# A recurrent-attention and MLP kernel on one core: the first score block, VectorE's last halves and the last output pieces are put elsewhere

## The edit

1. TensorE runs score block 0 of the next step ahead of output projection 2, right behind the last query projection, and no longer ahead of score block 1. ScalarE's program keeps its order of elements; the call for block 0 only moves into `projections`.
2. On VectorE the decay of the last query head comes before the low part of the last query. The accumulation of output projection 2 moves from the end of the projections to behind the decay of score block 0.
3. In the last group `finish` of output tile 2 leaves its place at the projections and runs beside that of tile 3, in the following step; for batch 2 both run on GpSimd in the last step.
4. The last batch's output is made in six pieces (two halves, two full tiles, two halves) in the place of eight halves, each with a PSUM bank of its own. Its inputs are loaded right behind the store of tile 1 of batch 2.

```diff
--- before.py
+++ after.py
@@ -175,8 +175,8 @@
         def st_bank(n):
             return bank[7] if is_first(n) else bank[3]
 
-        tail_ps = [[bank[5], bank[0], bank[4], bank[1]], [bank[2], bank[6], bank[7], bank[5]]]
-        TAIL = [(half, u) for half in (1, 0) for u in range(KT)]
+        tail_ps = [bank[5], bank[0], bank[4], bank[1], bank[2], bank[6]]
+        TAIL = [(0, slice(HALF, S)), (1, slice(HALF, S)), (2, slice(0, S)), (3, slice(0, S)), (0, slice(0, HALF)), (1, slice(0, HALF))]
 
         def tail_in(u):
 
@@ -452,16 +452,16 @@
                     if not (final and b >= NB - 2):
                         load_xn(n + 1, (b + 2) % NB)
                     if final and b < NB - 1:
-                        if b == NB - 2:
-                            load_tail(0)
-                        for u in range(1, KT):
-                            store_fin(b, u)
-                            if b < NB - 2:
+                        store_fin(b, 1)
+                        if b < NB - 2:
+                            load_fin(b + 1, 0)
+                            for u in range(2, KT):
+                                store_fin(b, u)
                                 load_fin(b + 1, u - 1)
-                            else:
+                            load_fin(b + 1, KT - 1)
+                        else:
+                            for u in range(KT):
                                 load_tail(u)
-                        if b < NB - 2:
-                            load_fin(b + 1, KT - 1)
 
             def load_tail(u):
                 tokens = slice((NB - 1) * S, NB * S)
@@ -471,10 +471,12 @@
                 sp.dma_start(tail_in(u)[:, 1, :], g_dram[u, :, tokens]).then_inc(tail_ld[u], 16)
 
             def last_stores():
-                for k, (half, u) in enumerate(TAIL):
+                for k, (u, cols) in enumerate(TAIL):
+                    if k in (2, 3):
+                        store_fin(NB - 2, k)
                     sp.wait_ge(tail_d, k + 1)
-                    sp.dma_start(out[u, :, bass.ts((NB - 1) * 2 + half, HALF)],
-                                 tail_in(u)[:, 0, bass.ts(half, HALF)]).then_inc(tail_stored, 16)
+                    sp.dma_start(out[u, :, (NB - 1) * S + cols.start:(NB - 1) * S + cols.stop],
+                                 tail_in(u)[:, 0, cols]).then_inc(tail_stored, 16)
 
             load_xn(0, 1)
             store_gates(3)
@@ -702,6 +704,7 @@
                 for other in beside.get("state", ()):
                     other()
                 st_round(n)
+                decayed_round(n, SC)
 
             def o_round(n, i):
                 act.wait_ge(d_used, n * NEL + SC + ODONE[i] + 1)
@@ -734,7 +737,7 @@
                 if start:
                     beside = {r: [lambda h=h: ow_split_hi(g, h) for h in hs] for r, hs in ((0, (0, 1, 2)), (1, (3,)))}
                 projections(n + 1, beside)
-                for t in range(HEAD):
+                for t in range(1, HEAD):
                     decayed_round(n + 1, SC + t)
 
             first = (NB - 1) * MT
@@ -1030,8 +1033,9 @@
                         q_decay_head(n, r - 2)
                     for other in after.get(r, ()):
                         other()
+                dve.wait_ge(qk_sum, n * QK + QK)
+                q_decay_head(n, HG - 1)
                 qk_rest(n, QK - 1)
-                q_decay_head(n, HG - 1)
 
             def decay_block(n, t):
                 j, h0, nh, i0, ni = BLOCKS[t]
@@ -1069,11 +1073,11 @@
 
             def tail_piece(k):
 
-                half, u = TAIL[k]
-                b, cols = NB - 1, bass.ts(half, HALF)
+                u, cols = TAIL[k]
+                b, width = NB - 1, cols.stop - cols.start
                 x, gate = tail_in(u)[:, 0, cols], tail_in(u)[:, 1, cols]
                 dve.wait_ge(tail_out, k + 1)
-                dve.tensor_tensor(acc[:, b, u, cols], tail_ps[k // KT][u][:, 0:HALF], acc[:, b, u, cols],
+                dve.tensor_tensor(acc[:, b, u, cols], tail_ps[k][:, 0:width], acc[:, b, u, cols],
                                   ALU.add).then_inc(tail_acc, 1)
                 dve.wait_ge(tail_ld[u], 32)
                 dve.wait_ge(tail_acc, k + 1)
@@ -1084,7 +1088,7 @@
             def step(n, g, b, start=False, edge=False, final=False, last=False):
                 def collect(u):
                     accumulate(n, g, b, u)
-                    if final and u < KT - 1:
+                    if final and u < KT - 2:
                         finish(n, b, u)
 
                 for t in range(HEAD, NBL):
@@ -1099,25 +1103,27 @@
                     rotate(n + 1, 0)
                 for i in range(2, NOT):
                     o_rest(n, i)
-                if final and not start:
-                    finish(n - 1, b - 1, KT - 1)
-                if edge:
-                    aw_split_lo(g + 1, 2)
-                    rotate(n + 1, 0)
-                if not last:
-                    beside = {}
-                    if edge:
-                        beside = {r: [lambda t=t: aw_split_lo(g + 1, t) for t in ts] for r, ts in ((0, (3, 4)),)}
-                    if start:
-                        beside = {r: [lambda h=h: ow_split_lo(g, h) for h in hs] for r, hs in ((0, (0, 1, 2)), (1, (3,)))}
-                    after = {r: [lambda u=r - 2: collect(u)] for r in (2, 3, 4)}
-                    projections(n + 1, g + 1 if edge else g, g + 1 if edge else None, beside, after)
                 if last:
                     for k in range(len(TAIL)):
                         tail_piece(k)
                     return
+                if final and not start:
+                    for u in (KT - 2, KT - 1):
+                        finish(n - 1, b - 1, u)
+                if edge:
+                    aw_split_lo(g + 1, 2)
+                    rotate(n + 1, 0)
+                beside = {}
+                if edge:
+                    beside = {r: [lambda t=t: aw_split_lo(g + 1, t) for t in ts] for r, ts in ((0, (3, 4)),)}
+                if start:
+                    beside = {r: [lambda h=h: ow_split_lo(g, h) for h in hs] for r, hs in ((0, (0, 1, 2)), (1, (3,)))}
+                after = {r: [lambda u=r - 2: collect(u)] for r in (2, 3)}
+                projections(n + 1, g + 1 if edge else g, g + 1 if edge else None, beside, after)
                 st_rest(n + 1)
-                for t in range(HEAD):
+                decay_block(n + 1, 0)
+                collect(KT - 2)
+                for t in range(1, HEAD):
                     decay_block(n + 1, t)
                 collect(KT - 1)
 
@@ -1181,10 +1187,20 @@
                 for e in range(SC):
                     decayed_rest(n, e)
 
+            def finish(n, b, u):
+
+                pool.wait_ge(acc_d, n * KT + KT + u + 1)
+                pool.wait_ge(fin_ld[u], b * 32 + 32)
+                pool.tensor_tensor(fin[:, u, 1, :], acc[:, b, u, :], fin[:, u, 1, :], ALU.mult).then_inc(fin_p, 1)
+                pool.wait_ge(fin_p, b * KT + u + 1)
+                pool.tensor_tensor(fin[:, u, 0, :], fin[:, u, 1, :], fin[:, u, 0, :], ALU.add).then_inc(fin_d, 1)
+
             def step(n, g, b, start=False, edge=False, final=False, last=False):
                 for t in range(HEAD, NBL):
                     decayed_rest(n, SC + t)
                 if last:
+                    for u in (KT - 2, KT - 1):
+                        finish(n - 1, b - 1, u)
                     return
                 projections(n + 1)
                 for t in range(HEAD):
@@ -1432,14 +1448,13 @@
 
             def last_out_projection(n):
                 pe.wait_ge(acc_d, n * KT + KT)
-                for k, (half, u) in enumerate(TAIL):
-                    if u == 0:
-
-                        pe.wait_ge(o_lo, n * NOT + (NOT if half == 0 else 2))
-                    if k == len(TAIL) - 1:
-                        pe.wait_ge(tail_acc, 1)
-                    products(tail_ps[k // KT][u][:, 0:HALF], [(ow[:, a, h, bass.ts(u, P)], o_r[:, c, h, bass.ts(half, HALF)])
-                                                              for h in range(HG) for a, c in SPLIT]).then_inc(tail_out, 1)
+                for k, (u, cols) in enumerate(TAIL):
+                    if k == 0:
+                        pe.wait_ge(o_lo, n * NOT + 2)
+                    elif k == 2:
+                        pe.wait_ge(o_lo, n * NOT + NOT)
+                    products(tail_ps[k][:, 0:cols.stop - cols.start], [(ow[:, a, h, bass.ts(u, P)], o_r[:, c, h, cols])
+                                                                       for h in range(HG) for a, c in SPLIT]).then_inc(tail_out, 1)
 
             def out_projection(n, g, u):
 
@@ -1473,10 +1488,10 @@
                     out_projection(n, g, 0)
 
                 projections(n + 1, g_edge, beside={2: [first_out], 3: [lambda: out_projection(n, g, 1)],
-                                                   4: [lambda: out_projection(n, g, 2)]})
```

(3 more changed lines are left out.)

## The computation

```python
xn = layernorm(x)
q, k, v = rope(xn @ wq.T), rope(xn @ wk.T), xn @ wv.T        # 16, 4, 4 heads of 128
# per chunk i, per head with decay lam, state kv carried on:
scores  = einsum('bhid,bhjd->bhij', qi, ki) * diag
o_intra = einsum('bhij,bhje->bhie', scores, vi)
o_inter = einsum('bhid,bhde->bhie', qi * q_dec, kv)
kv      = blk * kv + einsum('bhjd,bhje->bhde', ki * k_dec, vi)
s = concat(o_intra + o_inter) @ wo.T
fuse = silu(xn @ gate_w * gate_scale) * (xn @ up_w * up_scale)
return x + s * silu(fuse @ down_w * down_scale)
```

## Baseline

| what | value |
|---|---|
| time, median of 3 runs | 925.89 us (925.63 to 926.17) |
| the profiled execution's own time | 924.73 us |
| its span in the trace | 922.9 us |
| TensorE (PE) matmul busy | 899.3 us (97%) |
| VectorE (DVE) / ScalarE (ACT) / GpSimd (POOL) busy | 627.0 (68%) / 421.7 (46%) / 362.2 us (39%) |
| query decay on DVE, 128x256, out of SBUF, mean of 64 | 1135 ns |
| subtraction of the low part of d_r on POOL, 128x512, mean of 128 | 1329 ns |
| granted TensorE clock, mean | 0.998 |

### Its profile

How to read it: one execution, slowest core, us unless ns; L and a number is a source line. 1 busy time by engine, 2 the same in 40 slices (tenths; PEclk the granted TensorE clock), 3 DMA queues, 4 the chain that set the end, 5 groups by cost and what they waited for, 6 DMA issues and landing times.

```text
span 922.9 us, 12461 instructions
## 1 busy us (share of the span) xinstructions
PE 899.3 (97%) x4128; PEld 738.6 (80%) x4128; DVE 627.0 (68%) x915; ACT 421.7 (46%) x709; POOL 362.2 (39%) x267
## 2 busy tenths in 40 slices
PE   5999999999999999999999999999999999999996
PEld 4888888888888878888888888878888878878776
DVE  7778653586553346666687766776866678779686
ACT  3643533443432555444455344464554454543531
POOL 1011112121122565535535545455455364554541
PEclk9999999999999999999999999999999999999999
DMA  6792213469650542331443504333423145356352
GB/s 209 226 368 91 103 46 125 174 241 326 251 205 7 199 153 110 137 121 61 145 143 119 199 23 160 135 117 136 158 81 136 38 167 205 105 181 227 115 182 81
DMA packets 51403, 138.55 MB, mean 150 GB/s; under 512 B 4256, under 2 KB 25888, under 8 KB 45984
## 3 DMA queue, kind: packets, MB, share of 16 engines
q1 hardware_dynamic: 51360, 138.00, 42.5%
HBM read 96.04 MB, written 41.94 MB: 150 GB/s over the span
## 4 chain that ended last, share of the span: by engine, by line
PE 43%; issue 30%; POOL 19%; DVE 4%; ACT 1%; DMA 1%; POOLq 0%; SPq 0%; DVEq 0%; ACTq 0%
PE bank L1210 43%; POOL d_r L1168 10%; POOL rot L1177 9%; PE bank L1257 1%; DVE d_sb L1001 1%; DMA stage<-in_x_nat 1%; DMA tail_sb<-mlp_gate 1%; DVE q_r L994 0%; DVE d_sb L1046 0%; DVE rot L987 0%; ACT d_r L682 0%; ACT gout L538 0%; DVE rot L988 0%; ACT rot L662 0%; ACT st_r L671 0%
## 5 line engine op out<-in xcount | busy, mean ns | idle before, releaser
L1210 PE MATMUL bank<-xn,aw 128*128 128x512 f32 x960 | 228.6, 389 | 0.0
L1177 POOL TENSOR_TENSOR rot<-rot 128x512 f32<-128x512 f32 x80 | 127.8, 1597 | 236.6 <-DVE rot L988 236.6
L1210 PEld LDWEIGHTS bank<-xn,aw 128*128 128x128 f32 x960 | 179.2, 188 | 36.6
L1168 POOL TENSOR_TENSOR d_r<-d_sb,d_r 128x512 fp32r<-128x512 f32 x128 | 166.6, 1329 | 51.9 <-ACT d_r L682 51.9
L1210 PE MATMUL bank<-o_r,ow 128*128 128x512 f32 (+1 forms) x816 | 186.4, 379 | 0.0
L1210 PE MATMUL bank<-xn,gu_w 128*128 128x512 f32 x768 | 179.9, 389 | 0.0
L1210 PEld LDWEIGHTS bank<-xn,gu_w 128*128 128x128 f32 x768 | 144.2, 188 | 30.1
L1210 PEld LDWEIGHTS bank<-o_r,ow 128*128 128x128 f32 x816 | 145.7, 188 | 27.5
L682 ACT CAST d_r<-d_sb 128x512 fp32r<-128x512 f32 x128 | 78.9, 621 | 100.4 <-DVE d_sb L1046 67.1
L987 DVE TENSOR_TENSOR rot<-bank,rope 128x512 f32<-128x512 f32 x80 | 55.2, 690 | 98.0 <-ACT rot L662 97.8
L661 ACT COPY rot<-bank 64x512 f32<-64x512 f32 x80 | 46.7, 584 | 145.9 <-PE bank L1210 145.4
(11 more groups left out here) (75 smaller groups left out, 946.1 us busy)
## 6 DMA issues: line engine op xcount, KB each, us to landing
xn<-xn_split SPq DMA_DIRECT2D x15, 2048.0 KB, 7.8
v_decayed<-vd_split SPq DMA_DIRECT2D x32, 512.0 KB, 3.4
vd_r<-v_decayed SPq DMA_DIRECT2D x16, 1024.0 KB, 6.9
v_r<-v_split SPq DMA_DIRECT2D x16, 512.0 KB, 5.8
wst<-in_mlp_w SPq DMA_DIRECT2D x10, 768.0 KB, 5.3
xn_split<-xn SPq DMA_DIRECT2D x3, 2048.0 KB, 10.8
stage<-in_attn_w SPq DMA_DIRECT2D x4, 1280.0 KB, 6.1
stage<-in_x_nat SPq DMA_DIRECT2D x16, 256.0 KB, 4.7
```

The costliest lines, as they stand in the source:

```text
L1168: pool.tensor_tensor(d_r[:, slot(e), 1, :], d_sb[:, slot(e), :], d_r[:, slot(e), 0, :].bitcast(F32), ALU.subtract).then_inc(d_lo, 1)
L1177: pool.tensor_tensor(rot1[:, r % RRING, :], rot1[:, r % RRING, :], rot2[:, r % RRING, :], ALU.add).then_inc(qk_sum, 1)
L1210: last = pe.matmul(dst, a, b, start=start and x == 0, stop=stop and x == len(pairs) - 1)
```

## On the chip

Run time went down by 1.7%.

| | before | after |
|---|---|---|
| time, median | 925.76 us (4 runs) | 910.23 us (4 runs, 909.10 to 910.77) |
| ratio of after to before | | 0.9831, 95% interval 0.9815 to 0.9846 |
| profiled execution's own time, and its span | 924.73, 922.9 us | 909.1, 907.3 us |

The kernel is 1.7% faster, 15.5 us.

A forecast was written before the change was run, and what follows sets the result against it. TensorE, busy 97% of the span, was taken as the bound. Gains of 5.4 us (twelve boundaries), 5.0 (three) and 2.5 (end) sum to 12.9, less 0.9 for GpSimd: 913.9 us predicted, range 910.5 to 919.5.

The forecast's parts named there:

- the 0.15 us of gap left at each boundary: TensorE's step boundaries: 0.15 us of each gap stays, so twelve win 5.4 us and three of the last group 5.0.
- the 0.9 us taken off for GpSimd: Taken off the summed gain of 12.9 us, for VectorE being held up by GpSimd.
- the help expected of the early score block 0: Step boundaries: block 0 placed earlier gives the chain from last query to state product 0.68 us more.
- The gaps and their size: TensorE's step boundaries: hidden gaps of 0.6 us, and 1.8 us where `finish` runs on VectorE.
- the order on VectorE frees the chain by up to 0.7 us: Step boundaries: reordered VectorE frees the chain by up to 0.7 us, by 2 us where a `finish` stood in its way.
- The last group: Three boundaries with `finish` on VectorE: gap of 1.8 us, of which 1.65 is won at each, 5.0 us together.
- The end: Behind TensorE's last matmul: earlier loads leave about 1.9 us of VectorE's work instead of 4.4, 2.5 us less.
- strongest rival: 15 boundaries: TensorE waits about 1 us for the second query's low part, old gaps stay; about 938 us; chance of slower 0.03.

## Review

### Why the prediction was right in its direction and 3.5 us short

**Main cause.** On VectorE the decay of the last query head now comes ahead of the low part of the last query. With that swap alone, in the kernel before, the time fell from 925.80 us (the kernel before, measured again beside it) to 916.20, 9.6 of the 15.5 us. With it alone undone, the changed kernel took 919.42 us against 910.23. That decay releases ScalarE's casts, GpSimd's low part, VectorE's low part of the state, and the decay of score block 0, all of which TensorE waits for; the low part of the query is first needed by score block 1, and had room (ready at 664.80 us, block 1 starts at 665.42). Each of 15 step boundaries thereby gets back 0.6 us. Three steps of the prediction failed: the 0.15 us of gap left at each boundary (2.0 us of the miss), the 0.9 us taken off for GpSimd, and the help expected of the early score block 0, which is worth nothing.

**The gaps and their size: right.** The prediction read TensorE's hidden gaps as 0.6 us at twelve boundaries and 1.8 at the three of the last group, from the distances between starts. The distances from one key projection to the next shrank by 0.58 us on average and by 1.84 us.

**What closes them: partly wrong.** The prediction gave a part of it to score block 0, which was to give the chain 0.68 us more. With block 0 put back ahead of block 1 the changed kernel took 910.81 us, and from one key projection to the next passed 35.84 us against 35.82: block 0's place is worth nothing that can be measured. The product that had waited is that of the decayed queries with the state (`d_r,st_r`), which the prediction calls the state product. It stands behind the same work of TensorE either way, so its start doesn't move: from the last query projection to it pass 11.56 us with block 0 early (655.22 to 666.78) and 11.56 with block 0 late (692.79 to 704.35). And the decay of block 0 on VectorE comes behind the state's low part, which is later than the block in both orders. The other part of the step, that the order on VectorE frees the chain by up to 0.7 us, was right.

**What stays of the gaps: mis-sized, and the largest part of the miss.** The prediction left 0.15 us of gap at each boundary, without a reason, and so forecast 5.4 us for twelve boundaries and 5.0 for three. Measured were 6.9 and 5.5 us: the work between block 1 and the next key projection is 6.95 us, and it took 6.96. GpSimd's part arrived 0.5 us ahead of TensorE, and that was enough to leave no residue.

**The last group: right.** Its extra gap came from the accumulation and `finish` of tile 2 in front of the last head's decay. With them put back there the kernel took 914.02 us, 3.8 us more.

**The end: right in its cause, a little lucky in its size.** 2.5 us were forecast and 2.6 came. VectorE had waited 2.70 us for the gate of the last tile; with that tile's load late again in the changed kernel it waited 2.10 us, the end was 2.0 us longer and the kernel took 911.92 us. The forecast left 1.9 us of VectorE's work behind TensorE's last matmul, from 4.4; it was 2.0 (904.89 - 902.86). What made up for that, and more, is a term that the sum had left out: TensorE's merged pieces take 0.3 us less (11.37 against 11.66 us).

**The discount for GpSimd: wrong.** 0.9 us were taken off the sum for VectorE held up by GpSimd. It is held up: at the end two of its operations on 256 columns took 1.08 and 1.40 us, where 0.42 is usual. But before 900.03 us VectorE had waited 0.41 us for TensorE again, so the lost time lay in its room. With the `finish` of tiles 2 and 3 on VectorE instead, the end of the trace was 0.7 us longer, not shorter (911.29 us, not clear of noise against 910.23). At the 15 boundaries no cost of it is left either, since the gaps closed entirely.

Together: 1.5 + 0.5 us from the residue, 0.1 from the end and 0.9 from the discount are 3.0 of the 3.5 us by which the forecast fell short; the other 0.5 is within the spread of runs (909.1 to 910.8 us). The prediction's strongest rival, that TensorE waits about 1 us for the low part of the second query at the early block 0, did not come: that low part was ready at 655.79 us and block 0 started at 657.94.

The hold itself is visible in the kernel before. VectorE's low part of the query began at 668.41 us beside a subtraction of GpSimd's that ran to 669.04, and took 1.18 us against 0.69 elsewhere, while an accumulation that reads PSUM took its usual 0.68 beside the same subtraction. The Trainium skill, page "SBUF — State Buffer", section "Who interferes with whom", says that a VectorE instruction with two SBUF inputs contends with a GpSimd instruction that reads SBUF, and that "issue order, not op shape, decides who blocks". The trace agrees in both: where VectorE's operation had begun first (665.77), GpSimd's addition at 665.93 was the longer one, 1.67 us against 1.29 elsewhere. What the order on VectorE decides is only which of its operations is the one that waits: with the decay first it was ready 0.29 us behind GpSimd's end; behind the held low part it was ready 0.88 us behind GpSimd's end.

### What to carry to other kernels

When one engine makes two results from the same input, and one of them feeds a chain over three engines while the other has room, issue the chain's one first; this swap was worth 9.6 us of 926, more than all the rest of the change. Read hidden gaps of a 97% busy engine from the distances between starts, and check each proposed cure by asking whether it moves the start of the waiting operation or only work on the near side of it. Do not take a general discount for contention where the engine that is held up still waits for the bottleneck afterwards. The same swap won nothing at the first step's start, where the low part of the state, behind ScalarE's gate operations, came last (from the first score block to the next key projection 8.77 us before, 8.76 after).

### What the runs showed of the hardware

At most 4.8 us of TensorE's waits in the kernel before were listed for its score, state and value products, but 12.4 us were won at 15 boundaries: matmuls' modelled ends cover gaps of a few tenths of a microsecond. The waits of TensorE before, in total, times, longest us:

```profile
PE bank L1210 <- POOL d_r L1168: 3.2, 10, 0.8
PE bank L1210 <- DVE st_r L1011: 0.9, 2, 0.5
PE bank L1210 <- DVE q_r L994: 0.7, 3, 0.3
```

The rest was seen in starts alone. A VectorE operation held up by GpSimd also ended well before a full duration had passed behind GpSimd's end: 0.29 us behind it for 256 columns (0.42 alone) and 0.55 us for 512 (0.69 alone). And more held time on VectorE went with a faster kernel: the mean of the decay of 256 columns rose from 1135 to 1368 ns.
